# Embeddings streamed past held inputs for all chunks, in blocks of six, four and three

## The edit

Every chunk is now multiplied as the tail was: 64 inputs are held at a time and 68 columns streamed, eight matmuls a chunk into four banks. The streamed columns are a plane of four ones, set once in each buffer by GpSimd, and sixteen planes of four embedding values, which the host lays out by blocks; the plane of ones gives the sums by row. The ring has three slots of 6, 4 and 3 chunks (13 where it was 16), used in seven rounds, with TensorE as their only reader; buffers of 3, 2 and 1 chunks of their own take the tail, the last one in two halves. The sums on VectorE and GpSimd, the transposition and ScalarE's part of the ending go away; VectorE alone ends each half.

```diff
-CHUNKS = 4
-SLOTS = 4
-BLOCK = CHUNKS * P
-BLOCKS = BUCKETS // BLOCK
-HEAD = BUCKETS - BLOCKS * BLOCK
-HEAD_CHUNKS = [HEAD - P, P]
-LANE_CHUNKS = CHUNKS - 1
-READERS = 3
...
+QUAD = 4
+PLANES = DIM // QUAD
+MOVING = QUAD * (PLANES + 1)
+TILE = 64
+TILES = P // TILE
+CHUNKS = BUCKETS // P
+HEAD = BUCKETS - CHUNKS * P
+SLOTS = [6, 4, 3]
+ROUND = sum(SLOTS)
+ROUNDS = 7
+TAIL = [3, 2]
+LAST = 1
+assert HEAD + P * (ROUND * ROUNDS + sum(TAIL) + LAST) == BUCKETS
...
+    def source(first_bucket, chunks):
+        return packed[bass.ds(first_bucket, chunks * P), :].rearrange("(p c) f -> p (c f)", c=chunks)
...
-        ring = sb("ring", [P, SLOTS, CHUNKS, WIDTH])
-        head = sb("head", [P, len(HEAD_CHUNKS), WIDTH])
-        tail = sb("tail", [P, TAIL, WIDTH + 1])
...
+        def room(name, chunks):
+            return sb(name, [P, chunks * (QUAD + WIDTH)])
+        head = room("head", 1)
+        slots = [room(f"slot{s}", c) for s, c in enumerate(SLOTS)]
+        tails = [room(f"tail{i}", c) for i, c in enumerate(TAIL)]
+        last = room("last", LAST)
...
+        def moving(buffer, chunks, c, rows=P):
+            planes = buffer[0:rows, 0:chunks * MOVING].rearrange("p (q c e) -> p c q e", c=chunks, e=QUAD)
+            return planes[:, c]
+        def held(buffer, chunks, c, first_row, rows=P):
+            at = chunks * MOVING + c * ROWS + first_row
+            return buffer[0:rows, at:at + TILE]
...
+            sp.dma_start(head[0:HEAD, QUAD:], packed[0:HEAD, :]).then_inc(
+                head_loaded, 16)
+            first = HEAD
+            for s, c in enumerate(SLOTS):
+                sp.dma_start(slots[s][:, c * QUAD:], source(first, c)).then_inc(slot_loaded[s], 16)
+                first += c * P
             with sp.Fori(1, ROUNDS) as r:
+                first = HEAD
+                for s, c in enumerate(SLOTS):
+                    sp.wait_ge(slot_used[s], r)
+                    sp.dma_start(slots[s][:, c * QUAD:], source(r * (ROUND * P) + first, c)).then_inc(slot_loaded[s], 16)
+                    first += c * P
+            first = HEAD + ROUNDS * ROUND * P
+            for i, c in enumerate(TAIL):
+                sp.dma_start(tails[i][:, c * QUAD:], source(first, c)).then_inc(tail_loaded[i], 16)
+                first += c * P
+            src = packed[first:first + P, :]
+            cut = DIM + ROWS // HALVES
+            sp.dma_start(last[:, QUAD:QUAD + cut], src[:, 0:cut]).then_inc(last_loaded[0], 16)
+            sp.dma_start(last[:, QUAD + cut:], src[:, cut:]).then_inc(last_loaded[1], 16)
+            for h in range(HALVES):
+                own = slice(HALF_GROUPS * h, HALF_GROUPS * (h + 1))
+                sp.wait_ge(divided, 1 + h)
                 sp.dma_start(out[:, own, :], result[:, own, :]).then_inc(out_stored, 16)
+            sp.wait_ge(out_stored, 16 * HALVES)
...
+            def multiply(buffer, chunks, c, groups=range(GROUPS), rows=P, start=False, stop=False):
+                for g in groups:
+                    for t in range(TILES):
+                        mm = nc.tensor.matmul(by_row[TILE * t:TILE * (t + 1), g, 0:MOVING],
+                                              held(buffer, chunks, c, P * g + TILE * t, rows),
+                                              moving(buffer, chunks, c, rows), start=start, stop=stop)
                 return mm
 
+            pe.wait_ge(ones_set, 2 + len(SLOTS) + len(TAIL))
+            pe.wait_ge(head_loaded, 16)
+            multiply(head, 1, 0, rows=HEAD, start=True)
             with pe.Fori(0, ROUNDS) as r:
+                for s, chunks in enumerate(SLOTS):
                     pe.wait_ge(slot_loaded[s], (r + 1) * 16)
+                    for c in range(chunks):
+                        mm = multiply(slots[s], chunks, c)
                     mm.then_inc(slot_used[s], 1)
+            for i, chunks in enumerate(TAIL):
+                pe.wait_ge(tail_loaded[i], 16)
+                for c in range(chunks):
+                    multiply(tails[i], chunks, c)
+            for h in range(HALVES):
+                pe.wait_ge(last_loaded[h], 16)
+                multiply(last, 1, 0, groups=range(HALF_GROUPS * h, HALF_GROUPS * (h + 1)),
+                         stop=True).then_inc(half_summed, 1)
...
+            for h in range(HALVES):
+                own = slice(HALF_GROUPS * h, HALF_GROUPS * (h + 1))
+                sums = by_row[:, own, 0]
+                dve.wait_ge(half_summed, 1 + h)
+                nc.vector.tensor_scalar(positive[:, own], sums, 0.0, None, ALU.is_gt).then_inc(compared, 1)
+                nc.vector.reciprocal(inverse[:, own], sums).then_inc(inverted, 1)
+                if h == 0:
+                    dve.wait_ge(scale_cleared, 1)
+                dve.wait_ge(compared, 1 + h)
+                dve.wait_ge(inverted, 1 + h)
+                nc.vector.copy_predicated(scale[:, own], positive[:, own], inverse[:, own]).then_inc(scaled, 1)
+                dve.wait_ge(scaled, 1 + h)
+                nc.vector.tensor_tensor(result[:, own, :], by_row[:, own, QUAD:MOVING],
+                                        scale[:, own].unsqueeze(2).broadcast_to([P, HALF_GROUPS, DIM]),
+                                        ALU.mult).then_inc(divided, 1)
         @block.gpsimd
         def _(pool):
+            rooms = [(head, 1)] + list(zip(slots, SLOTS)) + list(zip(tails, TAIL)) + [(last, LAST)]
+            for buffer, chunks in rooms:
+                nc.gpsimd.memset(buffer[:, 0:chunks * QUAD], 1.0).then_inc(ones_set, 1)
+            nc.gpsimd.memset(scale[:, :], 0.0).then_inc(scale_cleared, 1)
...
+    for c in SLOTS * ROUNDS + TAIL + [LAST]:
+        own = slice(first, first + c * P)
+        e = embeddings[own].reshape(P, c, PLANES, QUAD).transpose(0, 2, 1, 3).reshape(P, c * DIM)
+        x = by_bucket[own].reshape(P, c * ROWS)
+        packed[own] = np.concatenate([e, x], axis=1).reshape(P * c, WIDTH)
+        first += c * P
```

More of the change, by code:

```diff
@@ L78, in weighted_mean_kernel @@
-        lane_sum = sb("lane_sum", [P, ROWS])
-        pool_acc = sb("pool_acc", [P, ROWS])
+        def room(name, chunks):
[4 more added lines that the diff above has]
+        last = room("last", LAST)
+        positive = sb("positive", [P, GROUPS], U32)
+        scale = sb("scale", [P, GROUPS])
         inverse = sb("inverse", [P, GROUPS])
-        positive = sb("positive", [P, GROUPS], U32)
@@ L82, in weighted_mean_kernel @@
-        quotient = sb("quotient", [P, GROUPS, DIM])
         result = sb("result", [P, GROUPS, DIM])
[L85 to L102, removed]
@@ L103, in weighted_mean_kernel @@
-        identity_step = sem("identity_step")
+        by_row = ctx.enter_context(nc.psum_tensor("by_row", [P, GROUPS, ROWS], F32))
+        head_loaded = sem("head_loaded")
+        slot_loaded = [sem(f"slot_loaded{s}") for s in range(len(SLOTS))]
+        slot_used = [sem(f"slot_used{s}") for s in range(len(SLOTS))]
+        tail_loaded = [sem(f"tail_loaded{i}") for i in range(len(TAIL))]
+        last_loaded = [sem(f"last_loaded{h}") for h in range(HALVES)]
         ones_set = sem("ones_set")
-        result_cleared = sem("result_cleared")
@@ L119, in _ @@
         def _(sp):
[L120 to L126, removed]
-            with sp.Fori(1, ROUNDS) as r:
-                for s in range(SLOTS):
-                    sp.wait_ge(slot_used[s], r * READERS)
-                    sp.dma_start(ring[:, s], block_source((r * SLOTS + s) * BLOCK + HEAD)).then_inc(slot_loaded[s], 16)
@@ L148, in _ @@
                 sp.dma_start(out[:, own, :], result[:, own, :]).then_inc(out_stored, 16)
-            sp.wait_ge(out_stored, 32)
+            sp.wait_ge(out_stored, 16 * HALVES)
         @block.tensor
         def _(pe):
[L153 to L158, removed]
-                return mm
@@ L161, in add_by_row @@
[L161 to L169, removed]
@@ L171, in _ @@
-            for i, n in enumerate(HEAD_CHUNKS):
-                pe.wait_ge(head_loaded[i], 16)
-                multiply(head[0:n, i, :], start=(i == 0))
+            def multiply(buffer, chunks, c, groups=range(GROUPS), rows=P, start=False, stop=False):
[4 more added lines that the diff above has]
+                                              moving(buffer, chunks, c, rows), start=start, stop=stop)
+                return mm
@@ L174, in _ @@
+            pe.wait_ge(ones_set, 2 + len(SLOTS) + len(TAIL))
+            pe.wait_ge(head_loaded, 16)
+            multiply(head, 1, 0, rows=HEAD, start=True)
             with pe.Fori(0, ROUNDS) as r:
-                for s in range(SLOTS):
+                for s, chunks in enumerate(SLOTS):
                     pe.wait_ge(slot_loaded[s], (r + 1) * 16)
-                    for c in range(CHUNKS):
-                        mm = multiply(ring[:, s, c, :])
+                    for c in range(chunks):
+                        mm = multiply(slots[s], chunks, c)
@@ L179, in _ @@
                     mm.then_inc(slot_used[s], 1)
[L180 to L199, removed]
```

(94 more changed lines are left out.)

46 lines of the change are left out of this document (7 added, 39 removed).

## What the kernel has to compute

```python
inputs: (512, 12500) float32, uniform 0 to 1      # r_inputs
embeddings: (12500, 64) float32
out = jnp.matmul(inputs, embeddings)              # (512, 64)
s = jnp.sum(inputs, axis=-1, keepdims=True)
out = jnp.where(s > 0, out / s, jnp.zeros_like(out))
```

## The kernel as it stood

| what | value |
|---|---|
| time, median of 3 runs | 80.38 us (79.91 to 81.59) |
| the profiled execution | span 77.8 us, from first to last instruction; no other time of it is given |
| TensorE matmul (PE) busy | 53.0 us, 68% |
| VectorE (DVE) busy | 45.5 us, 59% |
| GpSimd (POOL) busy | 28.4 us, 37% |
| share of the chain that ended last | DMA 65%, PE 24% |
| read from memory | 28.80 MB, 372 GB/s over the span |

### One profiled run, no edit

The page is one execution under the profiler, slowest core; times in us unless marked ns, Lnnn a source line. Parts: engine busy times, 40 slices in busy tenths (PEclk is TensorE's granted clock), DMA queues, the critical chain, the costliest instruction groups (busy, mean ns, idle before and its releaser), DMA issues.

```text
span 77.8 us, 1377 instructions
## 1 busy us (share of the span) xinstructions
PE 53.0 (68%) x520; PEld 30.1 (39%) x520; DVE 45.5 (59%) x36; ACT 2.2 (3%) x4; POOL 28.4 (37%) x31
## 2 busy tenths in 40 slices
PE   0280999975785595586578569559657798749930
PEld 0110556542352253244235225324423552439820
DVE  4540954774684495476468459548646869880060
ACT  6000000000000000000000000000000000100020
POOL 6100652562363265256246326525624624000000
PEclk9999999999999999999999999999999999999999
DMA  0999999999999999999999999999999999998002
GB/s 17 327 372 408 441 422 422 441 412 422 450 398 441 417 422 441 408 436 408 431 431 408 441 403 436 417 422 436 412 436 379 391 395 388 394 388 289 30 0 67
DMA packets 5860, 28.97 MB, mean 372 GB/s; under 512 B 654, under 2 KB 1166, under 8 KB 3298
## 3 DMA queue, kind: packets, MB, share of 16 engines
q1 hardware_dynamic: 5858, 28.93, 91.8%
HBM read 28.80 MB, written 0.13 MB: 372 GB/s over the span
## 4 chain that ended last, share of the span: by engine, by line
DMA 65%; PE 24%; SPq 4%; issue 1%; DVE 1%; ACT 0%; ACTq 0%; DVEq 0%
DMA ring<-packed_dram 52%; PE products L157 18%; DMA tail<-packed_dram 13%; PE by_row L166 6%; SPq L137 2%; SPq L139 1%; SPq L122 1%; SPq L131 0%; ACT quotient L281 0%; DVE quotient L264 0%; DVE result L258 0%; ACTq L63 0%; DVE positive L252 0%; DVE inverse L254 0%; DVEq L257 0%
## 5 line engine op out<-in xcount | busy, mean ns | idle before, releaser
L157 PE MATMUL products<-ring 128*64 128x256 f32 x348 | 44.6, 402 | 16.4 <-DMA ring<-packed_dram 16.1
L211 DVE TENSOR_TENSOR lane_acc<-ring,lane_acc 128x1536 f32<-128x1536 f32 x21 | 37.0, 1762 | 22.6 <-DMA ring<-packed_dram 22.6
L288 POOL TENSOR_TENSOR pool_acc<-ring,pool_acc 128x512 f32<-128x512 f32 x21 | 26.8, 1277 | 35.9 <-DMA ring<-packed_dram 35.9
L157 PEld LDWEIGHTS products<-ring 128*64 128x64 f32 x348 | 24.1, 143 | 37.2 <-DMA ring<-packed_dram 26.5
L166 PE MATMUL by_row<-tail 128*64 128x65 f32 x144 | 5.6, 227 | 1.2 <-DMA tail<-packed_dram 1.1
L166 PEld LDWEIGHTS by_row<-tail 128*64 128x64 f32 x144 | 4.8, 137 | 1.8 <-DMA tail<-packed_dram 1.4
L157 PE MATMUL products<-head 84*64 84x256 f32 (+1 forms) x8 | 2.2, 661 | 3.4 <-DMA head<-packed_dram 3.3
L252 DVE TENSOR_SCALAR positive<-by_row 128x2 uint32<-128x2 f32 x2 | 0.3, 154 | 4.3 <-PE by_row L166 4.3
L237 DVE TENSOR_TENSOR lane_total<-ring,lane_total 128x512 f32<-128x512 f32 x3 | 2.1, 697 | 0.3
L157 PEld LDWEIGHTS products<-head 84*64 84x64 f32 (+1 forms) x8 | 0.6, 205 | 4.2 <-DMA head<-packed_dram 4.2
L277 ACT COPY turned_in<-products 128x256 f32<-128x256 f32 x1 | 0.4, 372 | 64.6 <-PE products L157 64.6
(11 more groups left out here) (11 smaller groups left out, 2.6 us busy)
## 6 DMA issues: line engine op xcount, KB each, us to landing
ring<-packed_dram SPq DMA_DIRECT2D x20, 1152.0 KB, 8.9
tail<-packed_dram SPq DMA_DIRECT2D x8, 288.0 KB, 10.6
ring<-packed_dram SPq DMA_DIRECT2D x7, 288.0 KB, 7.7
head<-packed_dram SPq DMA_DIRECT2D x1, 288.0 KB, 3.2
head<-packed_dram SPq DMA_DIRECT2D x1, 189.0 KB
tail<-packed_dram SPq DMA_DIRECT2D x1, 160.0 KB, 11.4
tail<-packed_dram SPq DMA_DIRECT2D x1, 128.0 KB, 11.0
out_dram<-result SPq DMA_DIRECT2D x2, 64.0 KB, 1.5
```

The lines of the kernel that those rows point to most:

```text
L157: mm = nc.tensor.matmul(products[DIM * t:DIM * (t + 1), 0:TILE_ROWS], chunk[:, 0:DIM], chunk[:, first:first + TILE_ROWS], start=start, sto ...
L211: nc.vector.tensor_tensor(lane_acc[:, :, :], ring[:, s, 0:LANE_CHUNKS, DIM:], lane_acc[:, :, :], ALU.add).then_inc(block_added, 1)
L288: nc.gpsimd.tensor_tensor(pool_acc[:, :], ring[:, s, LANE_CHUNKS, DIM:], pool_acc[:, :], ALU.add).then_inc(pool_added, 1)
```

## On the chip

Slower: a run takes 23.7% more time than it did.

The changed kernel takes 99.42 us (median of 4 runs, 98.75 to 101.19) against 80.32: a ratio of 1.237 (95% interval 1.230 to 1.245), slower. The prediction said 87.5 us, 82.5 to 93.0. Times are medians over all executions of a kernel and ratios are taken over its faster executions alone, so a ratio need not be the quotient of the two medians.

The account below looks back on a forecast made before the run. Slot 0's use and refill, with the transfer queue running dry, bound the kernel: second load landed at 20.4, five more rounds to 70.4, nineteen chunks to 81.8, ending 3.1, span 84.9, plus 2.6: 87.5 us, range 82.5 to 93.0.

Parts of the forecast that it names:

- the queue runs dry: Transfer queue behind slot 0: seven chunks, 4.9 us of data, are less than 3.6 + 2.1 us, so it empties.
- slot 0 sets the round: Ring of 13 chunks: slot 0's use and refill make a round about 10.0 us instead of 9.05.
- TensorE's new form is no limit: Multiplying all chunks in the tail's form: 0.60 us a chunk, still under the transfers' 0.695.
- the last 19 chunks: TensorE's work after the five further rounds: 11.4 us, from 70.4 to 81.8.
- first term: the refill: Reloading slot 0's six chunks: 4.2 us of data and about 2.1 us for a transfer from an empty queue.
- the seven whole chunks: Data in the other two slots, behind slot 0: seven chunks, 4.9 us of transfers.
- second term: the use of slot 0: TensorE multiplying slot 0's six chunks before handing it back: 6 x 0.60 = 3.6 us.
- the way to over 92 us: Pauses of about two microseconds in each round slow TensorE down again: over 92 us; no chance of its own given.
- handing over: Between slot 0's use and refill: 0.1 us taken, by the reflection; the prediction does not list it separately.
- the ending: After the last chunks, to the span's end: shortens from 3.6 us before to 3.1.
- over its span: Median time against the profiled span: 2.6 us added to 84.9, giving 87.5 us.

## Looking back

### Why the prediction was right about the way and wrong about the size

**The main cause.** The ring's largest slot is handed back too late for what lies behind it. With three slots of 6, 4 and 3 chunks, the six-chunk slot had to be multiplied completely before its refill could be issued, and by then the transfers of the other seven chunks had run out; the DMA engines came nearly to a stop in every round (11 GB/s from 61.0 to 63.5 us in one of them), and 74.7 of the 97.0 us span were a single chain of that slot's loads and uses, 12.46 us a round where the data of 13 chunks need 9.05. Cutting the six into two slots of three, with the same 13 chunks and the same multiplication, took the kernel from 99.42 to 81.91 us; doubling the ring and keeping the blocks of six, to 79.78, the time of the kernel before.

**Right: the queue runs dry, and slot 0 sets the round.** Slot 0 is the slot of six chunks. The prediction compared its use by TensorE plus the delay of a fresh transfer (3.6 + 2.1 us) with the data of the seven chunks behind it (4.9 us), and found the queue empty before the refill. It made a round from one use and one refill of slot 0, and the trace of the changed kernel shows just this chain, six times over.

**Right: TensorE's new form is no limit.** It was put at 0.60 us a chunk, under the 0.695 that the transfers need. At full clock six chunks take 3.05 to 3.08 us, 0.51 a chunk, and the last 19 chunks took 10.49 us where 11.4 were forecast. That this form, with 16 weight loads a chunk and strided planes, is too slow is ruled out by the doubled ring, which has the same multiplication and took 79.78 us. (One row behind the 0.60 was misread: the 79 records in 2.84 us include sixteen of one-column matmuls that bring in the lane sums.)

**Wrong, first term: the refill.** It was put at 6.3 us (4.2 of data and 2.1 besides); the six refills took 43.80 us in all, 7.3 each, which is 6.0 us of the miss. The step that failed was to give the refill the engines to itself. From 63.50 to 69.78 us the engines moved 228 x 2.00 + 421 x 4.28 = 2.26 MB before the refill's 1.77 MB were reported complete; the other 0.49 MB belong to the blocks issued behind it, and at 421 GB/s they are 1.2 us, about what the refill ran over. The delay and the slow start (no data from 62.68 to 63.5 us, then 228 GB/s for 2 us) are, by an estimate from these rates, 0.8 + 0.9 us, within the 2.1. The same error stands in the seven whole chunks, 4.9 us, counted behind slot 0's landing: only 1.30 MB, 4.4 chunks, were still to come, since the next blocks had been under way. One reason is in the trace: the sixteen parts of a load do not land together. Of the load that landed at 57.74 us, fifteen had landed by 56.74, and the last came a full microsecond behind.

The Trainium skill, "DMA: Bandwidth & Descriptors", section "Anatomy of one DMA — SWDGE (gpsimd) path", gives a fixed part of about 2.0 us and 436 GB/s for transfers issued by GpSimd; by that, an estimate from the page, this refill would take 2.0 + 4.1 = 6.1 us. These transfers, issued by SyncE and with other blocks beside them, measured 6.9 to 8.2 us; the fit is not for this path, and here the measurement decides.

**Wrong, second term: the use of slot 0.** It was put at 3.6 us after the first round, without any fall of the clock; the five later uses took 25.17 us instead of 18.0. That the first one took 4.40 us where 5.8 were forecast hid 1.4 us of this, by luck, so that the term makes 5.8 us of the miss. The prediction named a slower TensorE after the pauses only as the way to over 92 us, beside its sum. It is what came: after each wait of 3.8 to 5.2 us the granted clock in the slot-0 stretch was 0.50 to 0.68 on average, a mixture of the two levels 1.2 and 2.4 GHz, and was back at 1.00 for most or all of the other two slots. At the full clock the same six chunks take 3.08 us.

Stretches of the changed kernel in which it works on slot 0, columns: width, busy time of PE, PEld, DVE, POOL, granted clock, DMA share, GB/s.

```profile
21.01:25.73 4.72, 4.72 (x104) 4.72 (x106) 0.00 (x0) 0.00 (x0) 0.64 0.57 240
32.97:38.57 5.60, 5.60 (x104) 5.60 (x106) 0.00 (x0) 0.00 (x0) 0.53 0.64 272
45.69:50.10 4.41, 4.41 (x104) 4.41 (x106) 0.00 (x0) 0.00 (x0) 0.68 0.89 376
57.78:62.50 4.72, 4.72 (x104) 4.72 (x106) 0.00 (x0) 0.00 (x0) 0.64 0.67 281
69.83:75.56 5.73, 5.73 (x102) 5.73 (x104) 0.00 (x0) 0.00 (x0) 0.50 0.64 270
```

The lower the clock (column 0.68 to 0.50), the longer the same six chunks (4.41 to 5.73 us). The Trainium skill describes this pattern in "TensorE: Matmul & The Clock Gate", section "HAM oscillation — how this bites in real kernels": short bursts of matmuls between waits for data start at the low clock every time. The rows agree for three of these five: the clock had fallen to the low level before the use began. In the uses from 21.01 and 57.78 us it fell 0.2 and 1.0 us after the first matmul, so that there the use did not start at the low clock.

**The sum.** 6.0 for the refill, 5.8 for the use, 0.8 for handing over (six times 0.23 us, from the last matmul to the issue and from the landing to the first matmul, where 0.1 was taken), less 0.9 for the last 19 chunks, plus 0.5 for the ending (3.6 us, not 3.1) is 12.2 us: but for rounding, the span of 97.0 against the 84.9 forecast. The profiled execution's time, 98.75 us, lies 1.75 us over its span, where 2.6 was taken.

**How far the clock is a cause.** It goes with the pauses: it fell after all six in the changed kernel, and after two of six in each of the runs that filled them. A longer use then delays the next load. By itself it is not the main cost. With 64 extra matmuls in each pause, whose result nobody reads, slot 0 was used in 3.08 us in four of the profiled execution's six rounds after the first, and the kernel still took 95.10 us: about 4 us better. The shorter use was partly given back: after a use at the full clock the refill took 8.1 us on average (the six in the chains of the two runs, with 48 or 64 extra matmuls), against 7.3. That it then runs beside the end of the blocks before it and the start of those behind is the likely reason, not shown by a run of its own; in the trace its parts land further apart (of the one that landed at 78.97 us, fourteen by 77.20). With the ring doubled the clock fell to 0.64 in two blocks of six and the time was 79.78 us all the same. How much more of the loss a clock held up in every round would return stays open, as the extra matmuls also cost some of the time they saved.

### What to carry to other kernels

In a ring, look at the largest slot by itself: its use, plus the time from the issue of its refill until data flow again, must fit in the time that the other slots' data take, and of these only what is still to come when the slot lands counts. Here that was 3.1 us at the full clock or 4.7 at the low one, plus 0.2 and 1.0 us, against 4.4 of seven chunks, 3.2 us. With slots of three the use is 1.6 us, and ten chunks lie behind. Many small slots of the same total are safer than a few large ones: 13 chunks cut 3, 3, 4, 3 took 81.91 us and cut 6, 4, 3 took 99.42. Where the sum leaves TensorE waiting several microseconds in each round, price its next block at the low clock too, since the longer use delays the next load.

### What the runs showed of the hardware that was not expected

- A block's landing is not the end of its turn: when slot 0 landed at 57.74 us, some 0.7 of the 2.06 MB of the seven chunks issued behind it had already moved. A refill issued earlier, after a use at the full clock, took longer to land (7.05 to 9.29 us, 8.1 on average, against 6.9 to 8.2, 7.3 on average).
- After an empty queue the transfers come back slowly: in all six rounds the trace has the first data 0.96 to 0.99 us after the issue of the load, and the one issued at 62.68 us then moved 228 GB/s from 63.5 to 65.5 us, and 421 after that.
- TensorE paused in places where the profile shows nothing to wait for: behind the loop, in the written-out code, 1.84 us in the run with 64 extra matmuls, 1.34 with 48 and 1.24 in the doubled ring; and inside the loop's first pass 1.47 us with 64 extra matmuls and 0.95 in the doubled ring. In each case the trace's instruction queue began to move 16 KB 0.6 to 1.4 us before the pause, so that a wait for code is likely; no run varied the code alone, and the kernels with shorter code have such transfers without a pause.
- At the start the granted clock reads 1.00 while six chunks take 4.40 us, against 3.05 to 3.08 later; this column does not show the slow start.
